# Three waits and a table of places in an eight-core chain of mixing, expert attention and gated linear attention: heads are turned on their own exponential, the factors one head sooner, and in run 0 the second sequence's end goes ahead of the weighing

## The chip, the cores and the metric

The kernel runs on the 8 cores of one Trainium2 chip. A core has TensorE (PE in the profile; PEld is its loading of weights), VectorE (DVE), ScalarE (ACT), GpSimd (POOL) and SyncE (SP), which here only issues transfers. Each engine works through its own list of instructions in the order in which they were written, and waits on semaphores that others raise. The 16 sequences are split two to a core; the cores don't talk to each other. The metric is the device time in microseconds of the slowest core, the median of the runs shown.

## The reference, cut to what matters

Six residual stages act on x of 16 x 256 x 128 floats. The second and third are the mixing attention and a feed-forward; the fourth and sixth are the same attention with experts ("moe" in the kernel); the fifth is gated linear attention ("gla").

```python
x = x + 0.5 * ffn(layernorm(x))
x = x + mixing_attention(layernorm(x))      # a scan, then 16 heads of width 8
x = x + 0.5 * ffn(layernorm(x))
x = x + 0.5 * expert_attention(layernorm(x))
x = x + gated_linear_attention(layernorm(x))
x = x + 0.5 * expert_attention(layernorm(x))

def expert_attention(x):                    # 8 heads of width 64, 8 experts
    q, k = x @ w_q, x @ w_k                 # per head
    gates = sigmoid(x @ w_gate)
    gm = one_hot(argmax(gates)) * gates
    values = einsum('bhne,ehdk,bnd->bhnk', gm, value_experts, x)
    attn = softmax(causal(q * SCALE @ k.T))
    out = einsum('bhij,bhjk->bhik', attn, values)
    return einsum('bhne,ehkd,bhnk->bhnd', gm, output_experts, out).sum(axis=1)
```

In the mixing attention, queries and keys are normalised, `attn = softmax(scores)`, `out = attn @ V`, and a last projection follows.

## The kernel before, in words

A core has two sequences, 0 and 1. The expert attention is run four times: run 0 for sequence 0 and run 1 for sequence 1 (the fourth stage), run 2 and run 3 again for sequences 0 and 1 (the sixth). Beside run 0 the second sequence's mixing attention and its third stage are worked off; beside runs 1 and 2 the gated linear attention of sequence 0 and 1; beside run 3 nothing. So run 1 can only begin its front when the second sequence has passed the third stage.

The order on each engine is written out by hand. Each stage is a generator on each engine that yields the point at which its next piece is due; the main loop counts points, and `beside.until(point)` works off all pieces due by then. The tables of points stand at the head of the file. In run 0 the points have 100 added. `AT_HEAD + h` (101 to 108 in run 0) comes after head h of the first half, `AT_PROBS + h` (109 to 116) after head h of the second half, `AT_WEIGH` (117) after the weighing on TensorE and ahead of the scaled outputs on VectorE, `AT_OUT + g` (118 to 133) after output group g.

A run on TensorE has three parts. The first half: for each pair of heads the score rows (L1100, L1102), and after them for each head one expert's values (L1117 to L1119, three matmuls of 512 columns), which VectorE selects (L1277). VectorE takes the row maxima (L1289) and ScalarE the exponentials (L1210) and their sums. The second half: `turn_probs(h)` turns a head's probabilities (L1143), ScalarE copies them scaled (L1219), and the remaining eight experts' values follow one a head. `turn_coefs` turns the factors 1/sum times the top gate, which VectorE works out from all eight heads' sums; ScalarE copies them, and SyncE sends them out to memory and loads them back spread over the partitions. Then `weigh` (L1155) and 16 output groups (L1169), each of eight matmuls on a tile that VectorE makes by multiplying masks with the scaled head outputs (L1314, L1322). The loaded factors are first used in L1314.

The mixing attention beside run 0 has 16 heads in pairs. At each pair's point TensorE works out its scores (L793) and, two pairs behind, one half of a weighing of four heads (L809); the last two points have a weighing alone. ScalarE takes one exponential a head (L853) and copies each weighed group (L843). Scores of the second sequence go to two banks only, so that a pair waits for the exponentials of all heads before it:

```python
        elif heads[1] >= len(banks):
            pe.wait_ge(s.exp_done, of(n, heads[1] + 1 - len(banks), H))
```

For pair p that is 2p exponentials. The group's copy is waited for by the next group's weighing (`oT_ready`). The second sequence's end is three pieces of TensorE: the head outputs are turned back (L869), the normalised ones are turned (L879), and projected (L886). VectorE divides (L901, L904) between the first two and adds the result to x (L910) behind the third. Its third stage, `ffn`, follows: statistics (L164 to L169), the root on GpSimd (L174), the normed rows (L183), turned on TensorE (L198), copied, multiplied (L354) and added (L389).

Below, "h0" to "h15" are the mixing attention's exponentials, "m0" to "m7" those of the expert attention's heads, and "pair p" the scores and the weighing at one point.

Of the kernel before, what the change touches and what calls it, by code (L numbers as in the profile page):

```python
# [46 lines left out]
EH, EK, NE = 8, 64, 8  # L47
# [24 lines left out]
A_END_AT = {"tensor": (36, 37, 38), "scalar": (37,), "vector": (36, 38)}  # L72
A_FFN_AT = {"tensor": (39, 40), "scalar": (39,), "vector": (38, 39, 40)}
A_FRONT_AT = {"tensor": (41, 42, 43, 44), "scalar": (41, 42, 43, 44), "vector": (40, 41, 44, 44, 44)}
B_ATTENTION_AT = {"tensor": (44, 44, 101, 101, 103, 103, 105, 105, 107, 107, 109, 109, 110, 110, 111, 111, 112, 112, 113, 113),
                  "scalar": (44, 44, 101, 102, 103, 104, 105, 106, 107, 108, 109, 109, 110, 110, 111, 111, 113)}
END_AT = {"tensor": (115, 116, 117), "scalar": (116,), "vector": (115, 117)}
FFN_AT = {"tensor": (120, 122), "scalar": (120,), "pool": (117, 119), "vector": (117, 119, 122)}
FRONT_AT = {"tensor": (25, 26, 26, 27), "scalar": (31, 32, 32, 32), "pool": (20, 20), "vector": (25, 25, 30, 32, 33)}

LOG_EXP_SET = "natural_log_exp_and_others"
# [2 lines left out]
def of(i, n=1, per=1):  # L84

    return i * per + n
# [831 lines left out]
Q_BANKS, K_BANKS, LOGIT_BANKS = E_BANKS, ((4, 2), (6, 5)), (1, 7)  # L918
ORDER = [(t, e) for e in range(NE) for t in range(TILES)]

COEFS_AT = 3


def moe_stage(nc, k):
# [150 lines left out]
def moe_tensor(pe, k, s, r, beside, following):  # L1075
# [54 lines left out]
    def turn_coefs():  # L1130

        pe.wait_ge(s.coef_ready, r + 1)
        pe.wait_ge(s.exp_done, of(r, EH, EH))
        pe.transpose(s_banks[2][0:TILES * EH, T:T + P], s.coef[:], w["ident"]).then_inc(s.coefs_turned, 1)

    def turn_probs(h):

        if h < 2:
            pe.wait_ge(s.exp_done, of(r, EH - 1 + h, EH))
        else:  # L1140
            pe.wait_ge(s.probsT_ready, of(r, h - 1, EH))
        for b in range(CAUSAL // P):
            ins = pe.transpose(s_banks[h % 2][:, b * P:(b + 1) * P], s.probs[:, h, b * P:(b + 1) * P], w["ident"])  # L1143
        ins.then_inc(s.probs_turned, 1)
# [38 lines left out]
    for h in range(EH):  # L1183
        turn_probs(h)
        expert_values(EH + h)
        if h == COEFS_AT:
            turn_coefs()
# [79 lines left out]
def moe_vector(dve, chain, k, s, r, beside, following):  # L1267
# [32 lines left out]
            beside.until(AT_HEAD + h)  # L1300
    for h in range(EH):
        select(EH + h)
        if h == 0:
            dve.wait_ge(s.exp_done, of(r, EH, EH))
            chain.link(dve.reciprocal(s.coef[:], s.sums[:]))
            dve.tensor_tensor(s.coef[:], s.coef[:], s.top_gate[:], ALU.mult).then_inc(s.coef_ready, 1)
        beside.until(AT_PROBS + h)
# [208 lines left out]
def build(nc, dram, shapes, out):  # L1516
    k = Stage(nc, None, "all")
    with ExitStack() as stack, nc.Block() as block:
# [68 lines left out]
        def _(pe):  # L1587
# [5 lines left out]
            second = Beside(mixer_front_tensor(pe, k, mixer, 1, B_FRONT_AT["tensor"]),  # L1593
                            attention_tensor(pe, k, mixer, 1, B_ATTENTION_AT["tensor"]),
                            mixer_end_tensor(pe, k, mixer, 1, END_AT["tensor"]), ffn_tensor(pe, k, ffn, 3, FFN_AT["tensor"]))
            in_turn(range(RUN), first, second)
# [10 lines left out]
        def _(act):  # L1607
# [8 lines left out]
            second = Beside(mixer_front_scalar(act, chain, k, mixer, 1, B_FRONT_AT["scalar"]),  # L1616
                            attention_scalar(act, k, mixer, 1, B_ATTENTION_AT["scalar"]),
                            mixer_end_scalar(act, k, mixer, 1, *END_AT["scalar"]), ffn_scalar(act, k, ffn, 3, *FFN_AT["scalar"]))
            in_turn(range(RUN), first, second, split_scalar(act, k, SPLIT_AT["scalar"]))
# [29 lines left out]
        def _(dve):  # L1649
# [5 lines left out]
            for point in range(5):  # L1655
# [6 lines left out]
            second = Beside(mixer_front_vector(dve, chain, k, mixer, 1, B_FRONT_AT["vector"]),  # L1662
                            mixer_end_vector(dve, chain, k, mixer, 1, END_AT["vector"]), ffn_vector(dve, chain, k, ffn, 3, FFN_AT["vector"]))
            for point in range(RUN):
# [96 lines left out]
```

## Time and profile before

| | |
|---|---|
| median of 3 runs | 300.76 us (300.15 to 303.11) |
| the profiled execution | 301.71 us |
| span of its slowest core (core 1) | 299.9 us |
| spans of its cores | 295.8 to 299.9 us |
| TensorE busy on core 1 | 262.8 us, 88% |
| VectorE busy | 213.0 us, 71% |
| ScalarE busy | 124.9 us, 42% |
| GpSimd busy | 56.6 us, 19% |

The span runs from the first to the last instruction of a core; the time is that of the whole execution, here 1.8 us more than the span. Times in the trace start at the core's first instruction. On core 1, run 0 goes from 84.2 to 143.5, run 1 to 200.3, run 2 to 256.6 and run 3 to the end. "Idle before" in a row of the timeline stands in brackets with what ended it. The granted clock of TensorE is 1.00 at 2.4 GHz and 0.50 at 1.2 GHz.

### The profile page before, as it was taken

The numbers are of one execution on the slowest core, as the hardware profiler recorded it, in microseconds if no ns is written. First come the engines' busy times: TensorE is split into PE (matmuls) and PEld (weight loads), VectorE is DVE, ScalarE is ACT, GpSimd is POOL, SyncE is SP. The second block draws the span as 40 slices with busy tenths as digits, with TensorE's granted clock in tenths as the row PEclk, the third lists the DMA queues.
The fourth block names the chain that finished last, engine by engine and source line by source line (L and its number), as shares of the span: only waits on it lengthen the run. The fifth ranks groups of instructions, "written<-read, shape, count | busy, mean of one in ns | idle before, by whom it ended". The sixth has DMA issues, their size and how long they took to land.

```text
span 299.9 us, 5130 instructions; the slowest of 8 cores (295.8 to 299.9 us)
## 1 busy us (share of the span) xinstructions
PE 262.8 (88%) x1933; PEld 202.0 (67%) x1933; DVE 213.0 (71%) x532; ACT 124.9 (42%) x356; POOL 56.6 (19%) x57
## 2 busy tenths in 40 slices
PE   8888799997989996979998698799887779998796
PEld 6566685455845565969667377795664669776696
DVE  2649969938576465386869977678798966885673
ACT  2155276821778950013478311316951113575000
POOL 4313016962000000020002521100035220000000
PEclk9899999999999998699999979999999999999799
DMA  7994000000019130000091200006502000094000
GB/s 151 328 323 177 2 0 0 3 2 0 0 46 214 30 71 0 2 0 0 15 248 29 70 0 0 2 0 147 140 5 71 0 0 2 28 238 95 15 2 17
DMA packets 7433, 18.57 MB, mean 62 GB/s; under 512 B 944, under 2 KB 4464, under 8 KB 7152
## 3 DMA queue, kind: packets, MB, share of 16 engines
q1 hardware_dynamic: 7408, 18.24, 23.3%
q8 instruction: 15, 0.25, 0.3%
q14 instruction: 10, 0.08, 0.1%
HBM read 17.81 MB, written 0.43 MB: 61 GB/s over the span
## 4 chain that ended last, share of the span: by engine, by line
PE 55%; DVE 26%; issue 7%; ACT 4%; POOL 4%; DMA 2%; POOLq 0%; SPq 0%; DVEq 0%; ACTq 0%
PE bank L1169 15%; PE bank L191 5%; DVE all_states L476 5%; PE bank L1117 4%; DVE mixer_vaug L1277 4%; PE bank L809 3%; PE bank L1119 3%; PE bank L1118 3%; PE bank L1155 2%; DVE all_turned_place L1322 2%; PE bank L793 2%; DMA moe_coefs<-coefs_out 2%; PE bank L1102 2%; PE bank L1100 2%; PE bank L1143 2%
## 5 line engine op out<-in xcount | busy, mean ns | idle before, releaser
L1277 DVE COPY_PREDICATED mixer_vaug<-moe_onehot,bank 128x512 f32<-128x512 uint32 x64 | 45.3, 729 | 15.4 <-PE bank L1119 15.3
L1169 PE MATMUL bank<-all_pack_moe_o,all_turned_place 128*128 128x128 f32 x352 | 47.9, 288 | 6.6 <-DVE all_turned_place L1322 6.4
L1169 PEld LDWEIGHTS bank<-all_pack_moe_o,all_turned_place 128*128 128x128 f32 x352 | 44.5, 202 | 8.6 <-issue 7.2
L191 PE MATMUL bank<-all_clock_rows 128*128 128x256 bf16 x275 | 39.1, 291 | 1.1 <-POOL all_clock_rows L239 1.1
L1322 DVE TENSOR_TENSOR all_turned_place<-moe_masks,mixer_probs 128x512 f32<-128x512 bf16 x44 | 30.6, 715 | 11.2 <-PE bank L1169 10.9
L1117 PE MATMUL bank<-all_experts_high,moe_n_high 128*128 128x512 f32 x64 | 30.6, 478 | 4.0 <-DVE mixer_vaug L1277 4.0
L191 PEld LDWEIGHTS bank<-all_clock_rows 128*128 128x128 bf16 x275 | 27.1, 104 | 9.7 <-issue 2.9
L1210 ACT ACTIVATE mixer_probs<-mixer_probs,moe_minus_max 128x128 f32<-128x128 f32 x64 | 28.3, 443 | 6.1 <-DVE moe_minus_max L1289 6.0
L1219 ACT ACTIVATE all_turned_place<-bank,moe_top_gate 128x256 f32<-128x256 f32 x64 | 23.4, 418 | 11.6 <-PE bank L1143 11.4
L476 DVE TENSOR_TENSOR_SCAN all_states<-all_decay,all_states 128x256 f32<-128x256 f32 x32 | 27.5, 900 | 0.0
L174 POOL TENSOR_TENSOR all_rstd<-all_var_eps,all_minus_half 128x2 f32<-128x2 f32 x12 | 8.4, 700 | 93.5 <-DVE all_var_eps L169 93.4
L1119 PE MATMUL bank<-all_experts_high,moe_n_low 128*128 128x512 f32 x64 | 25.3, 395 | 0.0
L1118 PE MATMUL bank<-all_low_moe_v,moe_n_high 128*128 128x512 f32 x64 | 25.1, 391 | 0.0
L1169 PE MATMUL bank<-all_pack_moe_o,moe_picked 128*128 128x128 f32 x160 | 23.2, 292 | 1.4 <-DVE moe_picked L1322 1.1
L1169 PEld LDWEIGHTS bank<-all_pack_moe_o,moe_picked 128*128 128x128 f32 x160 | 21.2, 206 | 2.3 <-DVE moe_picked L1322 2.3
L485 POOL TENSOR_TENSOR all_prod<-all_states,all_qT 128x1024 f32<-128x1024 f32 x6 | 14.2, 2373 | 30.3 <-DVE all_states L476 30.3
L1289 DVE CUSTOM_DVE_ANT_0 mixer_probs<-bank,all_pack_moe_masks 128x128 f32<-128x128 f32 x64 | 19.0, 355 | 1.0 <-PE bank L1102 0.6
L1117 PEld LDWEIGHTS bank<-all_experts_high,moe_n_high 128*128 128x128 f32 x64 | 12.0, 188 | 11.4 <-DVE mixer_vaug L1277 8.1
L1143 PE MATMUL bank<-all_pack_ffn,mixer_probs 128*128 128x128 f32 x96 | 16.2, 278 | 1.8 <-ACT mixer_probs L1210 1.8
L1322 DVE TENSOR_TENSOR moe_picked<-moe_masks,mixer_probs 128x512 f32<-128x512 bf16 x20 | 15.0, 750 | 2.2 <-PE bank L1169 1.5
L1143 PEld LDWEIGHTS bank<-all_pack_ffn,mixer_probs 128*128 128x128 f32 x96 | 11.3, 140 | 7.5 <-ACT mixer_probs L1210 2.6
L1155 PE MATMUL bank<-all_turned_place,mixer_vaug 128*64 128x256 f32 (+1 forms) x128 | 13.0, 363 | 2.9 <-DVE mixer_vaug L1277 2.5
(212 smaller groups left out, 440.1 us busy)
## 6 DMA issues: line engine op xcount, KB each, us to landing
moe_masks<-masks_out SPq DMA_DIRECT2D x32, 256.0 KB, 6.6
all_pack_moe_v<-in_moe_v SPq DMA_DIRECT2D x1, 2048.0 KB, 17.1
all_pack_moe_o<-in_moe_o SPq DMA_DIRECT2D x1, 2048.0 KB, 21.8
moe_coefs<-coefs_out SPq DMA_DIRECT2D x8, 256.0 KB, 4.7
all_pack_mix_back<-in_mix_back SPq DMA_DIRECT2D x1, 640.0 KB, 9.0
all_pack_moe_front<-in_moe_front SPq DMA_DIRECT2D x1, 608.0 KB, 11.0
all_pack_mix_front<-in_mix_front SPq DMA_DIRECT2D x1, 581.5 KB, 7.4
all_pack_gla<-in_gla SPq DMA_DIRECT2D x1, 520.5 KB, 22.3
```

Of the source, the lines that this page charges most:

```text
L191: pe.matmul(k.bank[bank][:, T:2 * T], k.clock_rows[:, 0:P], k.clock_rows[:], start=fresh, stop=True, skip_group_check=True)
L476: dve.tensor_tensor_scan(s.M[:, e, :], s.decay[:, n, :], s.kv[:, e, :], 0.0, ALU.mult, ALU.add).then_inc(s.scan_done, 1)
L1117: pe.matmul(out, high, k.experts_high[:, e, :], start=True, stop=False)
L1118: pe.matmul(out, high, k.experts_low[:, e, :], start=False, stop=False)
L1119: pe.matmul(out, low, k.experts_high[:, e, :], start=False, stop=True).then_inc(s.experts_ready, 1)
L1143: ins = pe.transpose(s_banks[h % 2][:, b * P:(b + 1) * P], s.probs[:, h, b * P:(b + 1) * P], w["ident"])
L1169: ins = pe.matmul(acc[:, t * C:(t + 1) * C], s.picked[g % 3][:, j, t * P:(t + 1) * P], w["moe_o"][:, p, e + j, :], start=(g == 0 and j == ...
L1210: ins = act.activation(s.probs[:, h, at], s.probs[:, h, at], ACT.Exp, scale=-1.0, bias=s.minus_max[:, h, t:t + 1], accum_out=s.sums[:, t * ...
L1219: ins = act.activation(s.probsT[:, h, at], s_banks[h % 2][:, at], ACT.Copy, scale=s.top_gate[:, t * EH + h:t * EH + h + 1])
L1277: dve.copy_predicated(s.values[:, t, :, :], s.onehot[:, t, :, e:e + 1].bitcast(U32).broadcast_to([P, EH, EK]), e_banks[j % 2][:, :].rearra ...
L1289: ins = dve.tensor_tensor_reduce(s.probs[:, h, at], s_banks[h % 3][:, at], k.w["mask_rows"][:, at], -1.0, -MASKED, ALU.add, ALU.min, s.min ...
L1322: dve.tensor_tensor(s.picked[g % 3], s.masks[:, p, e:e + 2, :], s.oT[:, p, :].unsqueeze(1).broadcast_to([P, 2, T]), ALU.mult).then_inc(s.p ...
```

## The change

There are three edits. First, `turn_probs(0)` and `turn_probs(1)` no longer wait for the exponentials of heads 6 and 7, but for the maxima of these heads (which free the bank) and, as every head now, for their own exponential. Second, the factors are turned after head 2 of the second half instead of head 3 (`COEFS_AT`); VectorE works them out after its second selection instead of its first; the wait in `turn_coefs` for all exponentials is gone, since the factors come behind them. Third, the tables for what runs beside run 0 have other numbers: the mixing attention's pairs, its exponentials, its end and the third stage are due sooner.

```diff
-B_ATTENTION_AT = {"tensor": (44, 44, 101, 101, 103, 103, 105, 105, 107, 107, 109, 109, 110, 110, 111, 111, 112, 112, 113, 113),
-                  "scalar": (44, 44, 101, 102, 103, 104, 105, 106, 107, 108, 109, 109, 110, 110, 111, 111, 113)}
-END_AT = {"tensor": (115, 116, 117), "scalar": (116,), "vector": (115, 117)}
-FFN_AT = {"tensor": (120, 122), "scalar": (120,), "pool": (117, 119), "vector": (117, 119, 122)}
+B_ATTENTION_AT = {"tensor": (44, 44, 101, 101, 103, 103, 104, 104, 105, 105, 107, 107, 108, 108, 109, 109, 110, 110, 112, 112),
+                  "scalar": (44, 44, 101, 102, 103, 104, 105, 106, 107, 107, 108, 108, 109, 109, 110, 110, 112)}
+END_AT = {"tensor": (113, 115, 116), "scalar": (115,), "vector": (114, 116)}
+FFN_AT = {"tensor": (117, 119), "scalar": (118,), "pool": (116, 117), "vector": (116, 117, 121)}
...
-COEFS_AT = 3
+COEFS_AT = 2
...
         pe.wait_ge(s.coef_ready, r + 1)
-        pe.wait_ge(s.exp_done, of(r, EH, EH))
...
         if h < 2:
-            pe.wait_ge(s.exp_done, of(r, EH - 1 + h, EH))
+            pe.wait_ge(s.max_done, of(r, EH - 1 + h, EH))
         else:
             pe.wait_ge(s.probsT_ready, of(r, h - 1, EH))
+        pe.wait_ge(s.exp_done, of(r, h + 1, EH))
...
-        if h == 0:
+        if h == COEFS_AT - 1:
             dve.wait_ge(s.exp_done, of(r, EH, EH))
```

On TensorE, in the first half of run 0, before: from the end of head 3's expert values. L1100 and L1102 are the score rows, L793 and L809 a pair's scores and weighing.

```order
L1119 MATMUL bank<-all_experts_high,moe_n_low 128x512
L1100 MATMUL bank<-moe_kT,moe_qT 128x128 x2
L1102 MATMUL bank<-moe_kT,moe_qT 128x256 x2
L1117 MATMUL bank<-all_experts_high,moe_n_high 128x512
L1118 MATMUL bank<-all_low_moe_v,moe_n_high 128x512
L1119 MATMUL bank<-all_experts_high,moe_n_low 128x512
L793 MATMUL bank<-mixer_second_turned 128x256 x4
L809 MATMUL bank<-all_states,mixer_second_vaug 32x256 x4
```

The same place after:

```order
L1119 MATMUL bank<-all_experts_high,moe_n_low 128x512
L793 MATMUL bank<-mixer_second_turned 128x256 x4
L809 MATMUL bank<-all_states,mixer_second_vaug 32x256 x4
L1100 MATMUL bank<-moe_kT,moe_qT 128x128 x2
L1102 MATMUL bank<-moe_kT,moe_qT 128x256 x2
L1117 MATMUL bank<-all_experts_high,moe_n_high 128x512
L1118 MATMUL bank<-all_low_moe_v,moe_n_high 128x512
L1119 MATMUL bank<-all_experts_high,moe_n_low 128x512
L793 MATMUL bank<-mixer_second_turned 128x256 x4
L809 MATMUL bank<-all_states,mixer_second_vaug 32x256 x4
```

Pair 3 moved ahead of the score rows of heads 4 and 5, and pair 4 now stands where pair 3 stood.

On TensorE, at the end of run 0's second half, before: the last head's expert values, then L879, the weighing L1155, and L886.

```order
L1119 MATMUL bank<-all_experts_high,moe_n_low 128x512
L879 MATMUL bank<-all_pack_ffn,mixer_on 128x128 x2
L1155 MATMUL bank<-all_turned_place,mixer_vaug 64x256 x2
...
L1155 MATMUL bank<-all_turned_place,mixer_vaug 64x128 x2
L886 MATMUL bank<-all_pack_mix_back,mixer_onT 128x128 x2
L1169 MATMUL bank<-all_pack_moe_o,all_turned_place 128x128 x8
L1169 MATMUL bank<-all_pack_moe_o,moe_picked 128x128 x4
L198 MATMUL bank<-all_pack_ffn,all_norm 128x128 x2
```

The same place after:

```order
L1119 MATMUL bank<-all_experts_high,moe_n_low 128x512
L886 MATMUL bank<-all_pack_mix_back,mixer_onT 128x128 x2
L1155 MATMUL bank<-all_turned_place,mixer_vaug 64x256 x2
...
L1155 MATMUL bank<-all_turned_place,mixer_vaug 64x128 x2
L198 MATMUL bank<-all_pack_ffn,all_norm 128x128 x2
L1169 MATMUL bank<-all_pack_moe_o,all_turned_place 128x128 x8
L354 MATMUL bank<-all_w_ffn,all_nT 128x128 x2
L1169 MATMUL bank<-all_pack_moe_o,moe_picked 128x128 x4
```

L879 went ahead of the last head, L886 ahead of the weighing, and the third stage's L198 and L354 ahead of the first and the third output group.

## Rows read from the trace of the kernel before

**Rows 1.** The cores: us from first to last instruction, mean granted TensorE clock

```profile
core 1: 299.9 us, clock 0.972
...
core 3: 299.0 us, clock 0.977
```

**Rows 2.** Windows, core 1: us, busy time of engines with instructions, granted clock, DMA

```profile
84.20:111.60 27.40, 27.40 (x200) 16.26 (x200) 16.68 (x53) 22.71 (x68) 0.00 (x0) 1.00 0.44 99
```

**Rows 3.** The chain that ended last, run 0's heads: start us, us, what

```profile
90.23 0.42 PE bank L1100 x4
...
94.30 0.43 PE bank L1102 x4
...
95.63 0.43 PE bank L793 x4
96.06 0.57 PE bank L809 x8
...
99.58 0.48 PE bank L1143 x3
...
100.75 0.43 PE bank L793 x4
```

**Rows 4.** Timeline, core 1, ScalarE in run 0: start us, us, engine, line

```profile
90.51 0.67 ACT L853 ACTIVATE all_states<-bank,all_exp_shift 128x512 f32<-128x512 f32 x1
...
95.44 0.40 ACT L1210 ACTIVATE mixer_probs<-mixer_probs,moe_minus_max 128x128 f32<-128x128 f32 x1 [0.37 <-DVE moe_minus_max L1289]
...
96.34 0.67 ACT L853 ACTIVATE all_states<-bank,all_exp_shift 128x512 f32<-128x512 f32 x1
...
98.36 0.71 ACT L1219 ACTIVATE all_turned_place<-bank,moe_top_gate 128x256 f32<-128x256 f32 x2
...
99.04 1.27 ACT L853 ACTIVATE all_states<-bank,all_exp_shift 128x512 f32<-128x512 f32 x2
...
100.20 0.39 ACT L843 ACTIVATE mixer_oT<-bank 128x256 f32<-128x256 f32 x1
```

**Rows 5.** The chain, end of run 0

```profile
111.61 0.40 PE bank L879 x2
...
115.30 0.66 PE bank L886 x4
...
115.98 0.43 DVE all_x L910
...
117.32 0.70 DVE mixer_probs L1314
...
118.88 5.46 PE bank L1169 x24
...
126.68 0.46 PE bank L354 x4
...
128.19 1.21 DVE all_turned_place L1322 x2
...
131.84 0.43 PE bank L198 x2
```

**Rows 6.** Windows, core 1, the first outputs of run 0

```profile
118.88:124.90 6.02, 6.02 (x28) 6.02 (x29) 3.58 (x7) 0.10 (x1) 0.73 (x1) 0.50 0.01 3
```

**Rows 7.** The chain of core 3, run 0 and run 3

```profile
112.37 0.40 PE bank L879 x2
...
131.35 0.42 PE bank L198 x2
...
281.63 14.62 PE bank L1169 x128
```

**Rows 8.** The chain of core 1, run 3

```profile
271.13 0.28 ACT moe_coefsT L1226
...
281.02 16.17 PE bank L1169 x128
```

**Rows 9.** Windows, core 1, second half of run 1's heads

```profile
160.20:171.90 11.70, 9.21 (x55) 6.32 (x53) 11.23 (x23) 5.97 (x18) 4.43 (x2) 1.00 0.19 47
```

## The prediction

> **What bounds the kernel now.** The list of cores comes first: core 1 ends last at 299.9 us, core 3 follows at 299.0 [rows 1]. The edits fall into different stages, so the next question is, stage by stage, which engine never stops. In the two halves of run 0 TensorE is busy for 27.40 of 27.40 us, and ScalarE for 22.71 [rows 2]: whatever makes TensorE wait there moves the end one for one, and ScalarE follows closely. At the end of run 0 TensorE does stop. The chain of waits shows L886 until 115.96, then VectorE's addition and statistics, L1314 at 117.32 and the first output group at 118.88 [rows 5]: 2.9 us without a matmul. Behind that stop the granted clock is 0.50, its lower level of 1.2 GHz, for the 6.02 us shown [rows 6]. In the second half of run 1 VectorE is busy for 11.23 of 11.70 us [rows 9]. In run 3, where nothing runs beside, the chain passes over the factors' copy and their transfers to the first output group [rows 8].
>
> **The pairs in run 0, moved sooner.** This is the largest term. A pair's scores wait for 2p exponentials. The tables give ScalarE the same places for h4 to h8 as before, while TensorE meets pairs 3 to 9 one or more heads sooner. Work out when each exponential is done against when TensorE asks. Durations: a pair is 0.43 + 0.57 = 1.00; one expert's values beside score rows are 95.63 - 94.73 = 0.90 [rows 3]. On ScalarE an expert head's exponential takes 96.34 - 95.44 = 0.90, a mixing head's (100.20 - 99.04)/2 = 0.58, a turned head's copy 99.04 - 98.36 = 0.68 [rows 4]; from the end of the score rows at 94.73 [rows 3] to the first exponential at 95.44 [rows 4], with the maxima between, it is 0.71.
> Pair 3 asks for h5 at 90.23, where the score rows stood [rows 3]; h5 runs from 90.51 to 91.09 [rows 4]. Wait 0.86.
> Pair 4 asks for h7, which stands behind m4, h6 and m5, and m4 needs the score rows that end one expert's values before pair 4: 0.71 + 0.90 + 0.58 + 0.90 + 0.58 = 3.67, less 0.90. Wait 2.77.
> Pair 5 asks for h9, now behind m6 and h8: 0.71 + 0.90 + 0.58 + 0.58 = 2.77, less 0.90. Wait 1.87.
> Pair 6 asks for h11, behind m7 and h10: 0.90 + 1.16 = 2.06 from pair 5's start, less a pair and an expert's values, 1.90. Wait 0.16.
> Pair 7 asks for h13, behind the first turned head's copy, which waits for pair 6 and the turning: 1.00 + 0.48 + 0.68 + 1.16 = 3.32, less 1.00 and the 1.17 of a turned head with its values (99.58 to 100.75 [rows 3]). Wait 1.15.
> Pair 8 asks for h15 and for the third group's copy behind it, which I put at 0.3 from the 0.39 of such a copy [rows 4]: 1.15 + 0.3 = 1.45.
> The sum is 8.3 us. Before, each of these pairs stood one place later and found its exponentials done. Nothing hides it: TensorE's own work is as much as before, and the score rows, on which VectorE's maxima and ScalarE wait, are queued behind the waiting pair. The lower end is 7, if hand-overs are shorter than I read them; the upper is 9.
>
> **The second sequence's end.** L869, L879 and L886 go ahead of the last heads or of the weighing. VectorE's division now stands behind one selection (point 114), while TensorE comes to L879 two turned heads after L869. Before, L879 began at 111.61 [rows 5] with hardly a wait; now I put 0.7, between 0 and 1.0 (one head's step). L879 itself, 0.40 [rows 5], is now ahead of the last expert's values. So these values end 8.3 + 0.7 + 0.4 = 9.4 us later.
> From there, before, it is 131.84 - 111.61 = 20.23 us to run 1's front, the second L198 [rows 5]. After: L886's 0.66 lies beside the last selection, about 0.8 until L910 starts. From L910 to the end of the statistics it is 117.32 - 115.98 = 1.34. For the root and the normed rows I read the front: the second tile of L1322 x2 starts near 128.8, L198 at 131.84, 3.05 us in all, of which a tile of 0.6 and statistics of 0.9 leave about 1.5. L1314 and the first tile are 118.88 - 117.32 = 1.56. That makes 5.2 us to the first output group, against 7.27 before. The weighing ends some 3.7 us after 111.61 before [rows 5] and about the same now, and L198 goes into the gap, so that TensorE's stop shrinks from 2.9 to about 1.0 us. Then the groups run at the upper level: 14.62/16 = 0.91 each [rows 7]. VectorE's tile 7 starts after five groups and L354, 5 x 0.91 + 0.46 + 0.2 = 5.2, and 3.05 later comes the front: 8.2. Together 13.4, a gain of 6.8 us on core 1. On core 3, which spends less time at half clock, it is 131.35 - 112.37 = 18.98 [rows 7], a gain of 5.6. What VectorE waited for in L389 behind L354 (127.14, [rows 5]) is gone in both: L354 now stands behind the first group, and L389 behind tile 3.
>
> **The clock in run 0's halves.** It was 1.00 throughout [rows 2]. The new waits are stops of up to 2.77 us; at the end of run 0 a stop of 2.9 us was followed by the half clock [rows 5, 6], and a stretch of 6.02 us at half clock costs 3.0. One such stretch behind pair 4 falls on expert values and score rows, which are on the path. Ends: 0 and 5 (two stretches). I take 2.5, nearest to the one stretch of rows 6, less what falls into waits.
> The Trainium skill ("TensorE: Matmul & The Clock Gate", Part 1: The HAM clock gate) says that the array's clock is throttled by default and that sustained activity releases it, which speaks against a change that adds stops. The trace agrees at the end of run 0 [rows 6]. Taken strictly, that rule would give rival (a) below, 306.8, where the rows of one such stretch give 304.3.
>
> **Turned heads and factors.** In runs 1 and 2 TensorE may turn head 0 before the last exponentials. But there VectorE is full [rows 9], and its selections and scans are as many as before, so the earlier turn fills nothing; the factors' place costs TensorE a short wait, hidden by the same queue: 0, between -0.3 and +0.5. In run 0 TensorE meets no wait at head 0 either way. In run 3 the factors' copy, 271.13 [rows 8], comes one head sooner. A head's step is near 1.0 us; the turn must now await VectorE behind its second selection. I take -1.0 us, between -1.1 and 0 (if the transfers land no sooner). Core 1 alone also ran its outputs of run 3 in 16.17 us against core 3's 14.62 [rows 7, 8]; with a shorter stop ahead of them I count those 1.5 as gained on core 1, between 0 and 1.5.
>
> **The sum.** Core 1: 8.3 + 0.7 + 0.4 - 6.8 + 2.5 + 0 - 1.0 - 1.5 = +2.6, so 302.5 us. Core 3: 8.3 + 0.7 + 0.4 - 5.6 + 2.5 - 1.0 = +5.3, so 304.3. The metric is the slowest core, and which one that is may change with each execution, so I take the middle, 303.4: +3.5 us against the span of 299.9. The profiled execution took 301.71 and would take 305.2. The median of the runs, 300.76, lies 0.95 lower. On it the forecast is **304.3 us**, +1.2%.
>
> **Rivals.** (a) More clock than I count: the low level comes back at pair 5 or at the waits ahead of pairs 7 and 8, 5 us in place of 2.5. That gives 306.8. For it speaks that the stops of 1.87, 1.15 and 1.45 us follow each other closely; against it, that part of the slower matmuls would fall into waits for ScalarE.
> (b) Not slower, even faster: ScalarE catches up. It has 4.7 us free in the two halves [rows 2], and if pairs 3 to 8 together waited for 2 us in place of 8.3, with no fall of the clock, the end's gain would win: 303.4 - 6.3 - 2.5 = 294.6, on the median 295.5. The place is ScalarE's queue ahead of h7; the point from which the change is no longer slower is 7.3 us of waits with the clock up. Against it: ScalarE's free time lies in waits for the maxima, and these hang on score rows behind the very pair that waits.
> (c) The same waits but the clock stays up: 303.4 - 2.5 = 300.9, on the median 301.8, no difference. For it: stops of 1.15 to 2.77 us with full work between them are shorter than the 2.9 of rows 5.
>
> **How the numbers follow.** The forecast has 0.42, (a) 0.22, (c) 0.24, (b) 0.12. Within 1% (297.75 to 303.77) is about what a measurement of this kernel can't tell from no change. The forecast's own spread is 302.3 to 306, two thirds of it above 303.77: slower has 0.28 + 0.22, about 0.49; the same 0.14 + 0.24 and a little of (b), 0.40; faster 0.11. The range leaves out (b)'s better part and the tail of (a): 299.0 to 308.0.
>
> **What would show it.** TensorE's idle time ahead of L793 and L809 in run 0, by pair, with the exponential L853 as what ended it: 8.3 us in all, the longest stop ahead of pair 4. The last expert's values of run 0 near 121 to 123.5 in place of 111.6. No half clock in run 0's outputs, and run 1's front 13.4 us after these values. A low granted clock between 94 and 110. In runs 1 and 2 no shift but the common one. In run 3 the factors' copy about 1 us sooner against the start of the run. The forecast is wrong if TensorE doesn't wait ahead of pair 4, or if the output stage stays as long as it was.

## The result and the profile after

The changed kernel took 309.36 us in the median of 4 runs (308.71 to 313.39), beside 300.98 for the kernel before (300.15 to 303.11, 4 runs). The ratio is 1.026, with a 95% interval of 1.019 to 1.033. It is slower, and by more than the range of the prediction allowed: 309.36 against a forecast of 304.3 and an upper end of 308.0. Ratios, here and below, compare only executions in the faster of the two states that a program on eight cores shows, while a time is the median of all its runs, so the two need not divide out.

The list of cores, after:

```profile
core 1: 307.0 us, clock 0.967
core 3: 307.0 us, clock 0.966
```

Core 1 was 299.9 and core 3 299.0 [rows 1], so 7.1 and 8.0 us were added. The profiled execution took 308.83.

The stops of TensorE in run 0 are the rows of its timeline that end in a bracket. Core 1, from its third pair to the second sequence's end (start us, us, engine, line, ... and in brackets the idle time before the row, with what ended it):

```profile
91.10 0.50 PE L793 MATMUL bank<-mixer_second_turned 32*128 32x256 f32 x4 [0.98 <-ACT all_states L853]
96.80 0.50 PE L793 MATMUL bank<-mixer_second_turned 32*128 32x256 f32 x4 [2.87 <-ACT all_states L853]
104.05 0.64 PE L793 MATMUL bank<-mixer_second_turned 32*128 32x256 f32 x4 [2.00 <-ACT all_states L853]
111.82 0.50 PE L793 MATMUL bank<-mixer_second_turned 32*128 32x256 f32 x4 [0.70 <-ACT all_states L853]
115.62 0.64 PE L809 MATMUL bank<-all_states,mixer_second_vaug 128*32 128x256 f32 x8 [1.56 <-ACT mixer_oT L843]
123.80 0.44 PE L879 MATMUL bank<-all_pack_ffn,mixer_on 128*128 128x128 f32 x2 [0.58 <-DVE mixer_on L904]
```

Before, TensorE had no idle time in this stretch [rows 2]. Now it stops ahead of pairs 3, 4, 5, 7 and 8 for 8.11 us, and for 0.58 ahead of L879. The windows of the same core show what came with the stops. The columns are the window, its length, the busy time of PE, PEld, DVE, ACT and POOL with counts, the granted clock, the DMA share and GB/s:

```profile
84.00:97.00 13.00, 9.10 (x63) 5.03 (x65) 7.05 (x29) 9.54 (x32) 0.00 (x0) 1.00 0.67 146
97.00:101.00 4.00, 4.00 (x23) 2.01 (x21) 0.73 (x1) 0.01 (x1) 0.00 (x0) 0.57 0.21 64
101.00:104.00 3.00, 1.05 (x5) 0.48 (x3) 1.84 (x9) 2.14 (x7) 0.00 (x0) 1.00 0.00 0
104.00:112.00 8.00, 7.26 (x35) 3.62 (x37) 1.46 (x2) 4.18 (x11) 0.00 (x0) 0.57 0.00 0
```

The clock is at its lower level, 1.2 GHz, for most of the time right behind pair 4's stop and again behind pair 5's: two windows with a mean of 0.57, where the kernel before had 1.00 [rows 2]. In them TensorE is busy nearly all the time, with few instructions. On each of the eight cores a stretch at the lower level begins between 96 and 102 us; in the kernel before no core has one between 84 and 117 us.

The chain of waits at the end of run 0, core 1, answers to [rows 5]:

```profile
123.80 0.44 PE bank L879 x2
...
125.91 0.41 DVE all_x L910
...
128.73 0.61 DVE mixer_probs L1314
...
130.23 2.02 PE bank L1169 x16
132.25 0.45 PE bank L354 x4
132.70 2.69 PE bank L1169 x24
...
138.56 0.42 PE bank L198 x2
```

The last expert's values end at 125.26, run 1's front stands at 138.56: 13.30 us in place of 20.23. The first 24 matmuls of the output groups took 5.46 us, mostly at half clock [rows 5, 6]; a stretch of 24 now takes 2.69. On core 3 the front L198 moved from 131.35 [rows 7] to 139.90, and its values end at 126.60, 13.30 ahead of it as well.

The chain in run 3, core 1, answers to [rows 8]:

```profile
277.10 0.28 ACT moe_coefsT L1226
...
277.72 3.86 DMA coefs_out<-moe_coefsT
...
282.25 4.22 DMA moe_coefs<-coefs_out
...
288.06 16.17 PE bank L1169 x128
```

The two transfers of the factors in the kernel before, which [rows 8] leaves out:

```profile
271.75 1.60 DMA coefs_out<-moe_coefsT
...
274.02 5.41 DMA moe_coefs<-coefs_out
```

The store to memory now takes 2.26 us more, the load behind it 1.19 less.

A run ends with VectorE's addition L1327. From L1127 at its start, run 0 took 66.22 us on core 1 (84.05 to 150.27), 59.38 before. Runs 1 and 2 took 56.80 and 56.34, 56.80 and 56.33 before. Run 3 took 40.85, 40.54 before. Of the 7.1 us added on core 1, 6.8 were added in run 0 and 0.3 in run 3.

In the second half of run 1 VectorE is as full as in [rows 9], 11.23 of 11.70 us:

```profile
166.93:178.63 11.70, 9.10 (x51) 5.91 (x51) 11.23 (x23) 5.84 (x18) 4.42 (x2) 1.00 0.18 47
```

### The profile page after: what moved, and what is told of

Read it like the earlier page. It is cut to its first block, busy times and chain, and to the rows that moved or that the text cites. A ratio compares the mean times of both kernels' runs of the same rounds, so it can differ in the third digit from the quotient of the medians.

```text
span 307.0 us, 5158 instructions; the slowest of 8 cores (302.9 to 307.0 us)
## 1 busy us (share of the span) xinstructions
PE 265.8 (87%) x1933; PEld 201.0 (65%) x1933; DVE 212.3 (69%) x532; ACT 125.0 (41%) x356; POOL 56.5 (18%) x57
## 4 chain that ended last, share of the span: by engine, by line
PE 51%; DVE 26%; ACT 8%; issue 7%; POOL 4%; DMA 2%; POOLq 0%; SPq 0%; DVEq 0%; ACTq 0%
PE bank L1169 14%; DVE all_states L476 4%; PE bank L191 4%; DVE mixer_vaug L1277 4%; PE bank L1117 3%; PE bank L809 3%; PE bank L1118 3%; PE bank L1119 3%; ACT all_states L853 2%; PE bank L793 2%; DVE all_turned_place L1322 2%; PE bank L1102 2%; PE bank L1100 2%; DVE all_norm L183 2%; ACT mixer_probs L1210 2%
## 5 line engine op out<-in xcount | busy, mean ns | idle before, releaser
L1169 PE MATMUL bank<-all_pack_moe_o,all_turned_place 128*128 128x128 f32 x352 | 45.1, 277 | 3.9 <-DVE all_turned_place L1322 3.6
L1169 PEld LDWEIGHTS bank<-all_pack_moe_o,all_turned_place 128*128 128x128 f32 x352 | 41.8, 192 | 5.9 <-issue 4.4
L191 PE MATMUL bank<-all_clock_rows 128*128 128x256 bf16 x275 | 38.1, 286 | 1.1 <-POOL all_clock_rows L239 1.1
L1322 DVE TENSOR_TENSOR all_turned_place<-moe_masks,mixer_probs 128x512 f32<-128x512 bf16 x44 | 30.6, 715 | 10.8 <-PE bank L1169 10.6
L1117 PE MATMUL bank<-all_experts_high,moe_n_high 128*128 128x512 f32 x64 | 32.2, 503 | 4.2 <-DVE mixer_vaug L1277 4.1
L1210 ACT ACTIVATE mixer_probs<-mixer_probs,moe_minus_max 128x128 f32<-128x128 f32 x64 | 28.3, 443 | 13.8 <-DVE moe_minus_max L1289 13.7
L1118 PE MATMUL bank<-all_low_moe_v,moe_n_high 128*128 128x512 f32 x64 | 26.3, 410 | 0.0
L1119 PE MATMUL bank<-all_experts_high,moe_n_low 128*128 128x512 f32 x64 | 26.1, 408 | 0.0
L1169 PE MATMUL bank<-all_pack_moe_o,moe_picked 128*128 128x128 f32 x160 | 22.3, 284 | 0.3
L1169 PEld LDWEIGHTS bank<-all_pack_moe_o,moe_picked 128*128 128x128 f32 x160 | 20.2, 198 | 1.0 <-DVE moe_picked L1322 1.0
L1322 DVE TENSOR_TENSOR moe_picked<-moe_masks,mixer_probs 128x512 f32<-128x512 bf16 x20 | 14.6, 729 | 2.1 <-PE bank L1169 1.5
L1155 PE MATMUL bank<-all_turned_place,mixer_vaug 128*64 128x256 f32 (+1 forms) x128 | 12.9, 360 | 2.9 <-DVE mixer_vaug L1277 2.5
```

The lines of the kernel that those rows point to most:

```text
L191: pe.matmul(k.bank[bank][:, T:2 * T], k.clock_rows[:, 0:P], k.clock_rows[:], start=fresh, stop=True, skip_group_check=True)
L1117: pe.matmul(out, high, k.experts_high[:, e, :], start=True, stop=False)
L1118: pe.matmul(out, high, k.experts_low[:, e, :], start=False, stop=False)
L1119: pe.matmul(out, low, k.experts_high[:, e, :], start=False, stop=True).then_inc(s.experts_ready, 1)
L1169: ins = pe.matmul(acc[:, t * C:(t + 1) * C], s.picked[g % 3][:, j, t * P:(t + 1) * P], w["moe_o"][:, p, e + j, :], start=(g == 0 and j == ...
L1210: ins = act.activation(s.probs[:, h, at], s.probs[:, h, at], ACT.Exp, scale=-1.0, bias=s.minus_max[:, h, t:t + 1], accum_out=s.sums[:, t * ...
```

## Experiments

My theory after the result, called A below: the pairs' waits are as forecast, and behind stops of some 2 us the half clock adds another 4 to 5 us, which the forecast put at 2.5; the second sequence's early end gives its gain by itself, and the factors' earlier turn gives nothing. Its rivals stand in the expectations. The first four kernels ran on one chip beside the kernel before (301.47 us), the two filled ones and the two with half the masks on another (300.90), the last three on a third (301.14). Lengths of run 0 are those of core 1, from L1127 to L1327, unless another core is named.

### The edits apart

**The tables alone**, without the edits to the waits and the factors:

```diff
-END_AT = {"tensor": (115, 116, 117), "scalar": (116,), "vector": (115, 117)}
+END_AT = {"tensor": (113, 115, 116), "scalar": (115,), "vector": (114, 116)}
... and likewise B_ATTENTION_AT and FFN_AT
```

> The kernel before with the third edit alone, the tables. Theory A (the pairs' waits for exponentials and the fall of the clock behind them cost more than the earlier end gives back): 8 to 9 us of TensorE's stops in run 0's halves, run 0 about 6.5 to 8 us longer on every core, the time 307 to 310 us. Rival B (the loss comes from the factors' earlier place, whose transfer falls among the loads of the masks in every run): within 1% of before, 299 to 303 us.

Measured: 311.13 us (before 301.47), ratio 1.031 (1.028 to 1.035). That is a little above theory A's 307 to 310, and far from B's 299 to 303. Run 0 took 66.3 us. The whole loss is in the tables. Its waits of TensorE in run 0, core 1 (waiting line, released by, us in all, times, longest):

```profile
PE bank L793 <- ACT all_states L853: 6.6, 4, 2.9
PE bank L809 <- ACT mixer_oT L843: 1.6, 1, 1.6
```

**The waits and the factors alone**, with the old tables:

```diff
-COEFS_AT = 3
+COEFS_AT = 2
...
-        pe.wait_ge(s.exp_done, of(r, EH, EH))
...
-            pe.wait_ge(s.exp_done, of(r, EH - 1 + h, EH))
+            pe.wait_ge(s.max_done, of(r, EH - 1 + h, EH))
...
+        pe.wait_ge(s.exp_done, of(r, h + 1, EH))
...
-        if h == 0:
+        if h == COEFS_AT - 1:
```

> The first two edits with the tables of before. Theory A: no stops in run 0's halves, runs 0 to 2 as before; in run 3 the factors are copied 0.8 us sooner, but their store lands between the mask loads and the first scaled output comes no sooner: 299.5 to 302.5 us, within 1%. Rival B: 304 us or more. Rival C (the factors' earlier place gains what the prediction counted, and other things ate it in the changed kernel): 298 to 300 us.

Measured: 301.27 us, ratio 0.999 (0.996 to 1.002). They bring nothing that the kernel's time shows, as forecast for runs 1 and 2. In run 3 of the profiled execution, whose mask loads are all there, the output groups began 23.72 us after the start of the run on core 1 in place of 24.35, and in the mean of the eight cores 22.98 in place of 23.40: gains of 0.6 and 0.4 us, where 1.0 was forecast.

**The pairs put back**, all else as in the change:

```diff
-B_ATTENTION_AT = {"tensor": (44, 44, 101, 101, 103, 103, 104, 104, 105, 105, 107, 107, ...
+B_ATTENTION_AT = {"tensor": (44, 44, 101, 101, 103, 103, 105, 105, 107, 107, 109, 109, ...
... and likewise its row "scalar"
```

> The changed kernel with the table of the mixing attention's pairs and exponentials of before; its end and the third stage stay sooner. Theory A: the stops ahead of the pairs are gone, one of some 0.4 us appears ahead of L869, the output stage of run 0 starts 5.2 us after the last expert's values at the upper clock: 292 to 295.5 us, 2 to 3% faster than before. Rival D (what is ahead of the weighing is itself the loss): 301 us or more.

Measured: 300.35 us (296.69 to 301.25), ratio 0.988 (0.980 to 0.996). Run 0 took 54.04 us, 12.2 less than in the changed kernel and 5.3 less than before, with the clock at 1.00 on core 1 and on five others; cores 6 and 7 had half clock from 84 and 85 us on, ahead of pair 3's place, and took 57.0 and 55.5. Waits and window, core 1, run 0:

```profile
PE bank L879 <- DVE mixer_on L904: 0.6, 1, 0.6
PE bank L869 <- ACT mixer_oT L843: 0.5, 1, 0.5
```

```profile
84.00:112.00 28.00, 26.92 (x197) 15.85 (x198) 16.31 (x53) 22.20 (x66) 0.00 (x0) 1.00 0.40 97
```

No wait for L853 is left. But the kernel's time missed theory A's 292 to 295.5: it fell by little, since it is that of the slowest core, and the cores differ. In the mean of all cores they ended 4.5 us sooner than before.

```profile
core 1: 290.6 us, clock 0.994
...
core 5: 299.0 us, clock 0.960
```

Core 5 has stretches of half clock near 168, 185, 226, 243 and 280 us, in the later runs; core 1 has almost none there.

**The second sequence's end alone**, on the kernel before:

```diff
-END_AT = {"tensor": (115, 116, 117), "scalar": (116,), "vector": (115, 117)}
-FFN_AT = {"tensor": (120, 122), "scalar": (120,), "pool": (117, 119), "vector": (117, 119, 122)}
+END_AT = {"tensor": (114, 115, 116), "scalar": (115,), "vector": (114, 116)}
+FFN_AT = {"tensor": (117, 119), "scalar": (118,), "pool": (116, 117), "vector": (116, 117, 121)}
```

> The kernel before in which only the second sequence's end and third stage are due sooner, L869 one head later than in the changed kernel (so that it finds its copy done), L879 and L886 where the changed kernel has them. Theory A: 292 to 295 us, run 0 shorter by 6.5 to 7 us on cores that had two low clock stretches there and by 5 to 6 us on the others; no stop over 0.3 us ahead of L869 and L879. Rival D: no gain.

Measured: 297.3 us (296.28 to 298.2), ratio 0.984 (0.979 to 0.989): faster than both kernels. Run 0 took 52.90 us, 6.5 less than before, and there is no stop ahead of L869 and L879, as theory A had it. Its 292 to 295 us for the kernel were missed: the slowest core kept only part of the gain, core 4, 296.4 us at a clock of 0.965, against 290.1 on core 3.

### Stops filled with matmuls on zeros

If the half clock comes from the stops, work for TensorE in them must keep it up. **The changed kernel, filled**: ahead of pairs 3, 4, 5, 7 and 8 come 7, 24, 16, 10 and 12 matmuls on zeros into a bank that is free by then.

```diff
+        if n and pair in FILL:
+            bank, maxima, count = FILL[pair]
+            pe.wait_ge(k.moe.max_done, maxima)
+            keep_clock(pe, k, bank, count, fresh=True)
```

> The changed kernel with zero matmuls of 128 x 256 (into score banks of the expert attention that are free) in the stops ahead of pairs 3, 4, 5, 7 and 8 of run 0. The waits for ScalarE stay, TensorE only works through them. Theory A (two terms: 8.7 us of waits, and 4 to 5 us because the clock falls behind them): the granted clock stays 1.00 in run 0's halves, the last expert's values end 4 to 5 us sooner than in the changed kernel, run 0 takes 61.5 to 62.5 us in place of 66.2, the time 304 to 306 us. Rival E (the stretches at half clock fall into waits anyway and cost nothing): run 0 as in the changed kernel, 309 us.

Measured: 306.06 us (before 300.90), ratio 1.019 (1.016 to 1.021); the changed kernel had 1.026. The timeline of TensorE, core 1:

```profile
95.27 2.79 PE L191 MATMUL bank<-all_clock_rows 128*128 128x256 bf16 x24
98.31 0.50 PE L793 MATMUL bank<-mixer_second_turned 32*128 32x256 f32 x4 [0.24 <-ACT all_states L857]
```

And its windows from L1132, which is L1127 here, to the end of the last expert's values:

```profile
85.55:98.50 12.95, 12.50 (x94) 7.88 (x96) 7.04 (x29) 9.54 (x32) 0.00 (x0) 1.00 0.70 159
98.50:113.50 15.00, 14.29 (x119) 8.75 (x121) 5.08 (x15) 8.49 (x23) 0.00 (x0) 1.00 0.03 8
113.50:123.55 10.05, 9.37 (x67) 6.77 (x62) 4.85 (x10) 5.37 (x15) 0.00 (x0) 1.00 0.21 53
```

The clock stays at 1.00, and the last expert's values end 37.48 us after the start of run 0, against 41.21 in the changed kernel and 27.45 before. So 3.7 us of the 13.8 were clock that the fillings gave back, net of what they cost: they and the waits left beside them come to 9.5 us, 1.4 more than the 8.11 us of stops. Together that is the 5.1 us that stretches of 3.4 and 6.8 us at half clock cost core 1 in the changed kernel. Run 0 took 62.46 us in place of 66.22. Of these 3.8 us the whole kernel kept 3.3: core 1 now had the half clock near 175 to 182 us, cores 0, 2, 3, 4, 5 and 7 within 84 to 93, up to the first filling. From 93 us to the last expert's values no core had any. Run 0 took 62.5 us on the two cores without the early stretch and 63.9 to 65.2 on the others.

**The kernel before, filled** behind L886, where it stopped for 2.9 us and then ran at half clock [rows 6]:

```diff
+    if n:
+        keep_clock(pe, k, 5, 22)
```

> The kernel before with 22 zero matmuls behind L886 of the second sequence, in the 2.9 us stop ahead of run 0's first output group. Theory A: the clock stays up there, run 0 takes 56.5 us in place of 59.3 on cores that had 6.8 us of low clock and 57.6 on the others, the time 297.5 to 300 us. Rival F (these stretches are covered by VectorE's tiles): no gain, 301 us.

Measured: 300.84 us, ratio 1.000 (0.998 to 1.001). Theory A's number for the kernel, 297.5 to 300, was wrong; what it said of the clock there held, as no core has half clock in the outputs of run 0 any more. Core 1 in the output stage, where the kernel before had a mean clock of 0.77 over the same window:

```profile
115.00:130.00 15.00, 13.00 (x118) 11.75 (x114) 9.29 (x24) 0.38 (x1) 1.88 (x3) 1.00 0.00 1
```

Run 0 took 57.12 us in place of 59.38. But core 0 has a stretch at half clock in the first half of run 0, which it did not have in the profile before, and its run 0 took 60.07:

```profile
85.00:93.00 8.00, 8.00 (x36) 4.39 (x35) 4.34 (x19) 4.97 (x17) 0.00 (x0) 0.57 0.52 132
```

That the filling put it there is not shown. The kernel with half the masks and the factors after head 3, described below, has the instructions of the kernel before up to run 3 and no filling, and four of its cores have the same stretch. Its core 6:

```profile
85.00:93.00 8.00, 8.00 (x36) 4.36 (x35) 4.35 (x19) 4.97 (x17) 0.00 (x0) 0.57 0.54 115
```

So one profiled execution beside another doesn't tell what a filling moved. Means over all eight cores, of ten executions with the filling and 13 without, do: the span was 297.25 us with it and 297.41 without, the clock 0.981 and 0.980. The half clock that left the outputs of run 0 came back elsewhere, for all cores together and not only on the slowest.

### One stop by itself

**Pair 4 alone sooner**, in the version with the pairs put back:

```diff
-  "tensor": (44, 44, 101, 101, 103, 103, 105, 105, 107, 107, 109, 109, ...
+  "tensor": (44, 44, 101, 101, 103, 103, 105, 105, 105, 105, 109, 109, ...
```

> All edits of the change, with the pairs at their places of before, except pair 4 alone, which stands at point 105 (its place after the change) in place of 107. The version with no pair moved took 54.0 us for run 0 on core 1, with TensorE's clock at 1.00 throughout, and 0.988 of before in time. Theory A (a stop costs its own length and then clock): TensorE stops once, 2.8 to 3.4 us (2.87 in the changed kernel, where pair 3 stopped it just ahead), and the granted clock shows a stretch at 0.50 within some 10 us of it that was not there without the stop; run 0 takes 54.0 + 3.1 + 1.7 to 3.4 = 58.8 to 60.5 us, the kernel about before's 301 (299 to 303). Theory B (only many stops in a row bring the clock down): the same stop, clock 1.00 around it, run 0 57.1 us, the kernel 3 us over the version with no pair moved, or less where the slowest core hides some. Theory C (a stop is made up later by the slack of the second half): run 0 under 56 us.

Measured: 301.04 us, ratio 1.001 (0.998 to 1.004). TensorE on core 1:

```profile
94.51 0.50 PE L793 MATMUL bank<-mixer_second_turned 32*128 32x256 f32 x4 [1.89 <-ACT all_states L853]
102.21 0.50 PE L793 MATMUL bank<-mixer_second_turned 32*128 32x256 f32 x4 [0.67 <-ACT all_states L853]
```

```profile
84.00:95.00 11.00, 9.11 (x69) 4.99 (x71) 6.86 (x29) 9.59 (x32) 0.00 (x0) 1.00 0.62 143
95.00:100.00 5.00, 5.00 (x26) 3.00 (x25) 2.14 (x10) 0.86 (x4) 0.00 (x0) 0.66 0.42 116
100.00:116.00 16.00, 14.25 (x111) 8.77 (x109) 7.29 (x15) 11.90 (x33) 0.00 (x0) 1.00 0.14 34
```

The stop is 1.89 us, shorter than the expected 2.8 to 3.4, since pair 3's work of 1.00 us stands right ahead of it. It is 1.87 to 1.90 on all eight cores, and all have a stretch at half clock beginning between 95.8 and 98.5 us; in the version with the pairs put back none has one there. Run 0 took 58.07 us, 4.0 more: 1.89 and 0.67 of waits, and 1.7 of clock, (1 - 0.66) x 5.00 from the middle window, come to 4.3. Theory A's mechanism holds, and its 58.8 to 60.5 us for run 0 were missed by the length of the stop. B, which has the clock at 1.00, falls with the window, and C's run 0 of under 56 us with the time. A single stop of 1.89 us, with TensorE at work before and behind it, was enough here.

**The same, filled** with 24 matmuls on zeros ahead of pair 4.

> The kernel with pair 4 alone at point 105, and ahead of it 24 matmuls on zeros into a free bank, so that TensorE works through the wait. Theory A: the clock stays at 1.00 around the place, run 0 takes 54.0 + 3.1 to 3.6 = 57.1 to 57.6 us, 1.7 to 3 us less than without the matmuls; the kernel's time falls by that only where no other stretch at 0.50 comes in its place. Theory B and C: no difference from the one without them, or slower by up to 0.5 us.

Measured: 302.94 us, ratio 1.006 (1.004 to 1.008). The matmuls took 2.79 us, 0.9 longer than the stop they filled. The clock is 1.00 around the place on all eight cores, here on core 3:

```profile
95.00:100.00 5.00, 5.00 (x45) 3.59 (x47) 0.36 (x1) 2.09 (x7) 0.00 (x0) 1.00 0.61 166
```

Run 0 took 57.73 us on core 1, 0.3 less in place of theory A's 1.7 to 3: the longer filling and a longer wait at a later pair (0.89 against 0.67) took back most of the 1.7 of clock. In the mean of the eight cores it was 58.9 against 58.7. The kernel is slower all the same: cores 0, 1 and 2, at clocks of 0.966 to 0.977, have two stretches at half clock in run 1, within 172 to 195 us, and core 5 one; without the filling these four had two in all. Over nine executions each and all cores the mean clock was 0.980 with the filling and 0.982 without. Why these places take it and when, I can't say.

### What hides the factors

**Half of the masks loaded in run 3**, once with the factors after head 2 (the waits and factors of the change) and once after head 3 (the kernel before). The masks of the odd heads are not loaded in run 3, so its outputs (L1314, L1322) are made with stale ones; the number of instructions that compute is unchanged.

```diff
-    for h in range(EH):
+    for h in range(0, EH, 2 if r == 3 else 1):
```

> The first two edits alone, and in run 3 only four of the eight mask loads (the other four keep run 2's masks, so run 3's output is another sequence's choice for half of the heads). Theory A (the factors' store queues behind mask loads that are still moving): with half the bytes the store lands in 1.2 to 1.8 us again, the factors' load is issued 1 us sooner than in the kernel with the same half loads and the old place. Rival G (the store is slower for another reason): 2.5 us or more as in the changed kernel.

> The kernel before with the same four mask loads left out in run 3. Theory A: the store of the factors takes 1.2 to 1.8 us, as before, since the masks had landed already; run 3 up to 0.5 us shorter than before at most.

Measured: 300.91 and 301.03 us, one run each. The chain in run 3 on core 1, factors after head 2:

```profile
274.84 1.54 PE bank L1155 x16
...
276.48 0.70 DVE mixer_probs L1314
...
278.04 14.62 PE bank L1169 x128
```

And after head 3:

```profile
271.14 0.28 ACT moe_coefsT L1226
...
271.75 1.45 DMA coefs_out<-moe_coefsT
...
273.89 4.35 DMA moe_coefs<-coefs_out
...
279.82 14.62 PE bank L1169 x128
```

With half the masks the load of the factors goes out 15.75 us after the start of run 3 (255.26) with the factors after head 2, 16.54 (from 256.68) after head 3: the 0.8 us are there. The output groups start 0.36 us sooner on core 1 (22.78 against 23.14), because with head 2 the chain no longer passes over the factors but over the weighing. In the mean of the eight cores they start at 22.87 against 22.91, so the 0.8 us reach the outputs in part on some cores, and not at all on others.

In the changed kernel, with all masks, the store alone takes 3.86 us against 1.60, and the load goes out 18.19 us after the start of run 3 in place of 16.70. The windows of 1.6 us from the end of the copy on, before and after, core 1, show how far the transfers ahead of it were done:

```profile
271.40:273.00 1.60, 1.60 (x11) 1.25 (x10) 1.11 (x2) 1.25 (x5) 0.00 (x0) 1.00 0.08 26
277.40:279.00 1.60, 1.60 (x11) 1.25 (x10) 0.75 (x2) 1.26 (x4) 0.00 (x0) 1.00 0.59 142
```

Before, the mask loads were nearly through (a DMA share of 0.08), and now they still moved (0.59). That fits theory A, but doesn't prove it. The same two edits with the old tables have all masks too, and there the store took 2.05 us on core 1 and 1.2 to 2.1 on all eight. With half the masks it took 1.2 to 1.5 on seven cores, and 2.72 on core 5, where nothing moved ahead of it and hardly anything beside it:

```profile
271.36:274.40 3.04, 3.04 (x20) 2.52 (x19) 1.77 (x4) 2.20 (x6) 0.00 (x0) 1.00 0.04 8
```

So what makes the store long in the changed kernel (1.6 to 3.9 us on its cores) stays open. Shown is that an earlier copy doesn't bring the outputs forward by as much: the transfers and the weighing stand between them.

### The fastest version

**The second sequence's end early, and two fillings** in runs 1 and 2, ahead of the last expert's values and of the weighing, where TensorE stopped for 1.14 and 0.82 us ahead of a stretch at half clock on core 4:

```diff
+        if r in (1, 2) and h == EH - 1:
+            pe.wait_ge(s.coefsT_ready, r + 1)
+            keep_clock(pe, k, S_BANKS[2], 9, fresh=True)
...
+    if r in (1, 2):
+        keep_clock(pe, k, S_BANKS[2], 7, fresh=True)
     weigh()
```

> Before, with the second sequence's end ahead of the weighing (the fastest version so far, 0.984 of before, where core 4, the slowest, had stretches at 0.50 at 165, 182, 223 and 240 us), and in runs 1 and 2 matmuls on zeros: 9 ahead of the last expert's values and 7 ahead of the weighing, where TensorE stops for 1.1 and 0.8 us. Theory A (stops of about 1 us ahead of the weighing bring the half clock too): these stretches go on most cores, the matmuls themselves cost 0 to 0.7 us a run, and the slowest core gains 1 to 4 us: 293 to 296 on 301, ratio 0.974 to 0.983. Theory D (the stretches move to another place when one is filled, as with the matmuls behind the end in the kernel before, which brought nothing): the same 0.984 or up to 0.988.

Measured: 296.09 us (295.1 to 296.27; before 301.14), ratio 0.983 (0.980 to 0.985). That is the fastest version, but its interval overlaps the 0.984 of the one without fillings, so their worth is not shown. The stretch near 165 us, which two cores had, is gone on all; the one near 183 is left on four. The stops alone don't decide it either: in the version without fillings core 3 has the same stops of 1.14 and 0.82 us at the same place and the clock at 1.00 there. Slowest and fastest core:

```profile
core 0: 289.2 us, clock 0.994
core 1: 294.5 us, clock 0.977
```

## Why the prediction was wrong

The direction was right, the size was not: +3.5 us forecast against the span, +7.1 on core 1 and +8.0 on core 3 measured. Two of its steps failed: the price of the clock in run 0's halves, and the gain in run 3. Step by step, on core 1:

- **The pairs in run 0**: 8.3 forecast, 8.11 measured. By pair, 0.86, 2.77, 1.87, 0.16, 1.15 and 1.45 forecast, and 0.98, 2.87, 2.00, none, 0.70 and 1.56 measured. Right, and with the pairs put back these waits are gone.
- **The second sequence's end**: L879's wait 0.7 forecast and 0.58 measured; its gain to run 1's front 6.8 forecast and 6.93 measured; first output group 5.2 us after the last expert's values, 4.97 measured. Right. By itself it is the faster version.
- **The clock in run 0's halves**: this step failed in size. It counted one stretch at half clock behind pair 4, 2.5 us. The last expert's values end 41.21 us after the start in place of 27.45; less 8.11, 0.58 and 0.40 that leaves 4.7 us. On core 3, by the same sum (42.19 against 27.46, less 7.63, 0.58 and 0.40), it is 6.1; there 1.7 of it belong to a stretch from 84.6 to 88.0, ahead of the first of these stops, which leaves 4.4. Core 1 has two stretches, one behind pair 4's stop and one, 6.8 us long, behind pair 5's of 2.00. The only measure was the stop of 2.9 us before the first output group [rows 5], and one stretch was read off it; a stop of 1.89 was followed by one too. Rival (a) had this mechanism at 5 us, the upper end of the step, and was the better forecast of run 0. On core 1 the clock was at 0.57 in two windows behind the stops, and at 1.00 throughout the halves with the stops filled. The Trainium skill ("TensorE: Matmul & The Clock Gate", Part 1: The HAM clock gate) says that the default state of the clock is throttled and that activity releases the throttle; by that rule the filled kernel would keep its clock, and the trace of core 1 agrees.
- **Turned heads and factors**: nothing in runs 1 and 2, right. In run 3 this step failed: -1.0 was forecast for the earlier copy, with the transfers behind it as long as before. The copy is 0.77 us sooner against the start of run 3 (13.69 against 14.46), but its store took 3.86 us instead of 1.60, with mask loads still moving, and the load 4.22 instead of 5.41, so that the outputs began 24.65 us after the start of the run in place of 24.35. With the first two edits alone they began at 23.72; why the store is longer beside the new tables stays open. And the -1.5 counted on core 1, because its outputs of run 3 took 16.17 us, was no gain of the change at all: that core again had a stretch at half clock there, near 288 to 292 us. Run 3 took 0.3 us more in place of 2.5 less.

On core 1 the two failed steps are 2.2 and 2.8 us, less the small surplus of the others; they account for the 4.5 us between +2.6 and +7.1. On core 3 the clock misses by 3.6 and run 3 by 1.5 (0.5 us more in place of 1.0 less), while its runs 1 and 2 together came out 1.0 us shorter and run 0 began 0.5 sooner. Rival (b) would have needed waits of 2 us in place of 8.3, and ScalarE caught up nowhere. Rival (c) fell, since the clock did not stay up. The chances: 0.49 stood on slower. The range was too narrow above because it took the clock's 5 us as an end while the gains of run 3 were kept whole; their other ends, 0 and 0, would have given 303.4 + 2.5 + 1.0 = 306.9 on the span and 307.8 on the median even for a middle core, and 308.7 on one like core 3.

## What to carry to other kernels

Where an engine is full and its queue is fixed by a table, moving an instruction ahead of what it waits for costs each wait in full, and TensorE's granted clock on top: price every new stop with a stretch at the lower level behind it, also one of 2 us. A copy made sooner gains only what the transfers behind it, and whatever else their reader waits for, let through. Split a table edit by the stage it acts on; here one part gained 6.5 us in run 0 and the other lost 12.2, and only together did they look like one change. With eight cores, a gain in one stage is kept only if the slowest core keeps it, so read the granted clock of all cores, and of more than one execution, before and after.

## What the runs showed of the hardware

- A single stop of TensorE of 1.87 to 1.90 us was followed by half clock on all eight cores (0.66 in the mean of 95 to 100 us on core 1); the same place with matmuls on zeros in the stop had 1.00 on all eight.
- Stops of 1.14 and 0.82 us close together were followed by half clock on cores 4 and 5 and not on core 3 of the same execution, with the same instructions.
- Filling one stop did not lower the kernel's time by what the clock gave back there. In the kernel before, run 0 became 2.3 us shorter on core 1 and the kernel 0.0; the mean clock of all cores was 0.981 with the filling and 0.980 without. With five stops filled in the changed kernel the mean clock rose from 0.964 to 0.981, and the kernel gained 3.3 us. What decides which core and which later stage is hit stays open: cores with the same instructions ended between 290.6 and 299.0 us in one execution.
- The store of the factors, 4 KB a transfer, took 1.2 to 3.9 us from core to core and kernel to kernel: 3.86 with a DMA share of 0.59 in its first part, and 2.72 with one of 0.04 throughout.
